# Attention value products issued as two half-width bursts per step, one behind each pair of score products

### What does this kernel compute?

```python
def _L0_attn_ref(x, sin, cos, w_qkv, b_qkv, w_proj, b_proj):
    ...
    b, n, c = x.shape
    qkv = (x @ w_qkv + b_qkv).reshape(b, n, 3, H, DH).transpose(2, 0, 3, 1, 4)
    q, k, v = (qkv[0], qkv[1], qkv[2])
    prefix = n - sin.shape[-2]
    q = jnp.concatenate([q[:, :, :prefix, :], _rope_apply(q[:, :, prefix:, :], sin, cos)], axis=-2)
    k = jnp.concatenate([k[:, :, :prefix, :], _rope_apply(k[:, :, prefix:, :], sin, cos)], axis=-2)
    scale = 1.0 / jnp.sqrt(jnp.asarray(DH, dtype=x.dtype))
    attn = jnp.einsum('bhqd,bhkd->bhqk', q, k) * scale
    attn = jax.nn.softmax(attn, axis=-1)
    out = jnp.einsum('bhqk,bhkd->bhqd', attn, v)
    out = out.transpose(0, 2, 1, 3).reshape(b, n, c)
    return out @ w_proj + b_proj
x = L0_attn_x
x = x + 0.5 * _L0_ffn_ref(_layernorm(x, axis=-1), ...)
x = x + _L0_attn_ref(_layernorm(x, axis=-1), ...)
x = x + 0.5 * _L0_ffn_ref(_layernorm(x, axis=-1), ...)
```

### What does the change do?

The value products of a step, four of 512 query columns, become eight of 256. The first four (columns 0 to 255) are issued right behind score pair 0, the second four (columns 256 to 511) right behind score pair 1. Maximum 2 and maximum 3 then stand side by side at the end of the step. Only the first half waits for the exponentials, and only the second one signals the step as summed. The four products of the first half at u == 0 carry the start flag.

```diff
--- before.py
+++ after.py
@@ -1192,6 +1192,7 @@
                 block = scope.enter_context(nc.Block())
                 HALFS = 2 * KT
                 MS = 4 * KT
+                VC = CHUNK // 2
 
                 def maxima_of(x, u):
 
@@ -1300,18 +1301,22 @@
                                                    hq[r // 2][SIDE * e:SIDE * e + MROWS, c:c + CHUNK], start=True, stop=True)
                         ins.then_inc(scored, 1)
 
-                    def values(x, u, r):
-
-                        pe.wait_ge(exped, HALFS * x + 2 * u + 2)
-                        if u == 0:
-                            pe.wait_ge(v_ready, x // 2 + 1)
-                            wait(pe, o_out, x)
+                    def values(x, u, r, part):
+
+                        if part == 0:
+                            pe.wait_ge(exped, HALFS * x + 2 * u + 2)
+                            if u == 0:
+                                pe.wait_ge(v_ready, x // 2 + 1)
+                                wait(pe, o_out, x)
+                        cols = slice(part * VC, (part + 1) * VC)
                         for e in range(2):
                             for g in range(2):
                                 j = 2 * e + g
-                                ins = nc.tensor.matmul(pO[32 * j:32 * (j + 1), :], vh[r // 2][:, u, e, :], pt[u % RING][:, g, e, :],
-                                                       start=(u == 0), stop=(u == KT - 1))
-                        ins.then_inc(summed, 1)
+
+                                ins = nc.tensor.matmul(pO[32 * j:32 * (j + 1), cols], vh[r // 2][:, u, e, :], pt[u % RING][:, g, e, cols],
+                                                       start=(u == 0 and part == 0), stop=(u == KT - 1), skip_group_check=True)
+                        if part:
+                            ins.then_inc(summed, 1)
 
                     for t in range(EARLY, LEAD):
                         maxima(0, t, 0, 0, 4)
@@ -1327,21 +1332,23 @@
                                         pe.wait_ge(inited, 1)
                                     pe.wait_ge(m_rows[r % 2], MROW_LOADS * (x // 2 + 1))
                                 scores(x, u, 0, r)
-
+                            if real and u:
+                                values(x, u - 1, r, 0)
+                            elif real and not (isinstance(x, int) and x == 0):
+                                values(x - 1, KT - 1, (r - 1) % CYCLE, 0)
                             if exists(h):
                                 maxima(h, t, mr, 0, 2)
                             if real:
                                 scores(x, u, 1, r)
+                            if real and u:
+                                values(x, u - 1, r, 1)
+                            elif real and not (isinstance(x, int) and x == 0):
+                                values(x - 1, KT - 1, (r - 1) % CYCLE, 1)
                             if exists(h):
-                                maxima(h, t, mr, 2, 3)
-                            if real and u:
-                                values(x, u - 1, r)
-                            elif real and not (isinstance(x, int) and x == 0):
-                                values(x - 1, KT - 1, (r - 1) % CYCLE)
-                            if exists(h):
-                                maxima(h, t, mr, 3, 4)
+                                maxima(h, t, mr, 2, 4)
                     run(pe, body)
-                    values(UNITS - 1, KT - 1, CYCLE - 1)
+                    for part in range(2):
+                        values(UNITS - 1, KT - 1, CYCLE - 1, part)
 
                 @block.scalar
                 def _(act):
```

### Where does the old version spend its time?

The page is one execution under the profiler, slowest core; times in us unless marked ns, Lnnn a source line. Parts: engine busy times, 40 slices in busy tenths (PEclk is TensorE's granted clock), DMA queues, the critical chain, the costliest instruction groups (busy, mean ns, idle before and its releaser), DMA issues. The chain is left out here.

```text
span 2497.1 us, 39367 instructions
## 1 busy us (share of the span) xinstructions
PE 2136.3 (86%) x12753; PEld 1207.3 (48%) x12753; DVE 1956.5 (78%) x3742; ACT 1257.1 (50%) x1333; POOL 517.0 (21%) x484
## 2 busy tenths in 40 slices
PE   4279996787999999999999999999999995649997
PEld 4279995443333333333333333333333324549997
DVE  5466674887899998998998998998999936746665
ACT  2132322210677776776776776776777781223222
POOL 5734343662000000000000000000000003634443
PEclk9999998985899999999999999998999997769999
DMA  7533445232000000000000000000000013414442
GB/s 256 192 103 93 90 111 150 103 130 90 3 33 7 34 31 24 17 31 27 14 31 32 9 34 32 6 35 31 6 34 33 12 39 116 165 53 115 114 95 40
DMA packets 99283, 160.67 MB, mean 64 GB/s; under 512 B 15524, under 2 KB 70116, under 8 KB 95972
## 3 DMA queue, kind: packets, MB, share of 16 engines
q1 hardware_dynamic: 78980, 124.35, 14.7%
q0 software_dynamic: 17664, 27.41, 5.7%
q10 hardware_dynamic: 2464, 6.60, 0.7%
HBM read 94.15 MB, written 67.85 MB: 65 GB/s over the span
## 5 line engine op out<-in xcount | busy, mean ns | idle before, releaser
L1374 DVE TENSOR_REDUCE mx<-pM 128x1 f32<-128x512 f32 x2032 | 1261.8, 682 | 138.8 <-PE pM L968 123.5
L1361 ACT ACTIVATE pt<-pS 128x1024 f32<-128x1024 f32 x1024 | 995.5, 1021 | 448.7 <-PE pS L1299 448.2
L968 PE MATMUL pM<-hk,hq 48*128 48x512 f32 x2032 | 774.4, 465 | 71.5 <-DVE mx L1374 35.6
L968 PEld LDWEIGHTS pM<-hk,hq 48*128 48x128 f32 x2032 | 352.2, 191 | 758.9 <-DVE mx L1374 723.2
L1299 PE MATMUL pS<-hq,hk 50*128 50x512 f32 x2048 | 627.1, 432 | 15.7 <-issue 13.0
L1312 PE MATMUL pOv<-pt,vh 128*32 128x512 f32 x4096 | 558.8, 618 | 0.7 <-ACT pt L1361 0.7
L1299 PEld LDWEIGHTS pS<-hq,hk 50*128 50x128 f32 x2048 | 316.2, 189 | 43.9 <-ACT pt L1361 24.1
L1429 POOL CAST mp<-mx 128x16 fp32r<-128x16 f32 x32 | 6.3, 197 | 1380.5 <-DVE mx L1382 1380.5
L854 ACT ACTIVATE hfe<-pHe,b1ce 128x640 f32<-128x640 f32 x128 | 101.5, 794 | 346.4 <-PE pHe L805 182.3
L1312 PEld LDWEIGHTS pOv<-pt,vh 128*32 128x32 f32 x4096 | 81.2, 108 | 133.4 <-issue 112.4
L577 POOL DMA_INDIRECT slots<-rowsr,destr x128 | 127.6, 997 | 50.4 <-issue 37.1
(11 more groups left out here) (159 smaller groups left out, 2760.0 us busy)
## 6 DMA issues: line engine op xcount, KB each, us to landing
W<-L_ffn_w SPq DMA_DIRECT2D x32, 1024.0 KB, 8.0
qk_parts<-spl SPq DMA_DIRECT2D x32, 512.0 KB, 2.8
XEe<-slots SPq DMA_DIRECT2D x16, 645.0 KB, 4.3
hq<-qk_parts SPq DMA_DIRECT2D x32, 256.0 KB
hk<-qk_parts SPq DMA_DIRECT2D x32, 256.0 KB
attn<-oe SPq DMA_DIRECT2D x64, 128.0 KB
slots<-empty ACTq DMA_DIRECT2D x8, 645.0 KB, 11.7
XR<-L_attn_x SPq DMA_DIRECT2D x8, 512.0 KB, 5.5
```

The costliest lines, as they stand in the source:

```text
L968: return nc.tensor.matmul(bank, q[r:r + QROWS, t * P:(t + 1) * P], k[r:r + QROWS, j * CHUNK:(j + 1) * CHUNK], start=True, stop=True)
L1361: nc.scalar.activation(pt[u % RING][:, g], pS[:, g], ACT.Exp, scale=DH ** -0.5).then_inc(exped, 1)
L1374: nc.vector.tensor_reduce(out=mx4[q][:, s:s + 1], in_=pM[:, bank[s], :], axis=AX.X, op=ALU.max).then_inc(m_reduced, 1)
```

### How fast was the old version?

| | |
|---|---|
| median of 3 runs | 2501.86 us (2486.95 to 2503.55) |
| the profiled execution | 2499.26 us, span 2497.1 us |
| TensorE (PE) busy | 2136.3 us, 86% |
| TensorE weight loads (PEld) | 1207.3 us, 48% |
| VectorE (DVE) busy | 1956.5 us, 78% |
| ScalarE (ACT) busy | 1257.1 us, 50% |
| 1300 to 1600 us, inside the attention | PE 281.03, DVE 266.49, ACT 207.85 us of 300, granted clock 0.97 |

### Did it help?

The edit saved 1.1% of the run time.

The kernel took 2473.46 us in the median of 7 runs (2454.16 to 2497.25), against 2493.93 us for the kernel before, measured beside it. The ratio is 0.9889 with a 95% interval of 0.9852 to 0.9926. The profiled execution took 2454.16 us and is the quickest of the seven, so its trace shows 45 us of gain (span 2452.0 against 2497.1). That difference is part of what has to be explained.

A forecast was written before the change was run, and what follows sets the result against it. A loop of score tile, reduction, freed bank and whole value burst was taken to bound each step at 2.70 us. A step of 2.61 us saves 0.09 times 512, 46 us off 2502, giving 2456 us, range 2395 to 2540.

The forecast's parts named there:

- a closed chain: In each attention step, score tile, reduction, next tile and value burst form a loop: 0.54 + 0.74 + 0.43 + 0.99 = 2.70 us.
- the new step at 2.61 us: Attention step after the change, down from 2.70 to about 2.61 us, limited by TensorE and VectorE in turn.
- 0.09 x 512 = 46 us: Forecast gain over the attention's 512 steps: 0.09 us each, 46 us off 2502.
- VectorE's own floor: VectorE's four score tile reductions in a step, 0.63 us each, need 2.52 us.
- about 0.3 us more TensorE work a step: Added turn and half bursts in each step, bringing TensorE itself to some 2.5 to 2.7 us.
- A half burst took 0.57 us, as estimated: Half of the value products in a step, estimated at about 0.57 us, not half of 0.99.
- The strongest way to the other side: Doubled turns and earlier exponential waits outweigh the removed stall: 2.8 us a step, about 2553 us; slower by over 1%: 0.24.
- earlier waits for the exponentials: The first half burst waits earlier for exponentials of 1.02 us each, with expected slack of only 0.1 to 0.2 us.
- the 2456 forecast: Predicted time of the whole changed kernel: 2456 us, range 2395 to 2540.

### Why was the prediction right in direction and range, and where its sum was off?

In the attention TensorE issues, in each of 512 steps, score products whose row maxima VectorE takes, score products for ScalarE's exponentials, and one burst of value products. Sixteen steps make a unit. A unit is called undisturbed where no jump of the loop falls into it.

- **What bound the kernel: right.** The prediction read a closed chain out of one step: the score tile issued behind the values, its reduction on VectorE, the next tile into the freed bank, the whole value burst of 0.99 us, 2.70 us in all, with VectorE idle for 0.22 us of it. Runs confirm that this chain sets the step. With the burst left whole but moved ahead of two score tiles, the chain measured 1.28 + 0.66 + 0.99 = 2.93 us and the unit rose from 43.97 to 47.8 us at full clock. With the burst halved but left in place, the unit stayed at 44.0 us and the kernel at 1.0001 of its time. Halving alone brought nothing and moving the whole burst cost time; the gain came with halves that stand apart. Whether the side-by-side place of the last two score tiles is needed as well no run shows.

- **The main cause of the gain.** With half a burst between the pairs of score tiles, VectorE starves far less. It ran ten tiles in 6.35 us without a gap, its idle time in an undisturbed unit fell from 3.3 to 1.1 us, and the unit from 43.97 to 42.08 us. That would be 31 x 1.89 = 59 us over the attention.

- **The step's length: a mis-sized term.** The prediction put the new step at 2.61 us, limited by TensorE and VectorE in turn, and so the gain at 0.09 x 512 = 46 us. The step measured 2.51 us, the 2.52 us that the prediction had named as VectorE's own floor. Its term of about 0.3 us more TensorE work a step was too large. A half burst took 0.57 us, as estimated, so two halves apart take 1.14 us where the two together take 1.00, and the added turns are 0.14 us. TensorE had the room for them once it no longer waited on VectorE. They show where there are no maxima to hide behind: in the last unit the old order takes about 2.0 us a step (three steps' value bursts at 2039.81, 2041.66 and 2043.82), and the new one 2.19 us (1995.41 to 1997.60).

- **Work once a unit, which had no term.** Per step the unit gained 1.89 / 16 = 0.12 us and not 0.19. VectorE has about 1 us of other work in each unit, which before fell in good part into its idle time. VectorE is busy 41.0 of the 42.1 us of a unit now. That the prediction's 0.09 us lies near the 0.12 is partly luck: the step was put too long, and this work was left out.

- **The end of the attention, which had no term.** From VectorE's last mark of a unit to the last copy out of the value bank it took 47.1 us after the change and 43.0 before, so 4 us went back there.

- **The missing term: the clock behind the loop's jumps.** The sum multiplied one step by 512 and left out the five places where the loop jumps back. There TensorE stands still (2.59 us at one of them before the change, 3.58 us after it), the granted clock falls to 0.50, the lower of its two levels, 1.2 GHz, and the unit takes 48 to 60 us after the change. In the profiled execution the five jump units took 252.5 us before and 252.4 us after, so they gained nothing. In another execution of the changed kernel they took 263.8 us. The changed order stands still about 1 us longer at each jump, is slower at the half clock (4.32 us a step against 4.16), and stayed there longer in all: 65 and 92 us behind the five jumps in two traces, against 51 us before. At single jumps it stayed longer (23.9 us against 10.3) or shorter (6.8 against 13.6). Its whole runs went from 2454 us at a mean clock of 0.932 to 2476 us at 0.919.

- **The proof that this is where much of the rest went.** With the loop written out there is no jump, and the clock is 1.00 from 700 to 1885 us. The kernel before then took 2460.4 us and the changed one 2420.3 us. The lead is 40.1 us, a ratio of 0.984 in place of 0.989, where with the loop it was 20.5 us by the medians and 27.7 by the means. So a third to a half of those 40 us was given back behind the jumps. Of what is left between 40 and 59 us, 4 us are the end of the attention, and another 4 are one late dip of the clock, in a unit that took 52.2 us with the changed order and 47.9 with the old. Written out, the undisturbed unit also gains a little less, from 43.88 to 42.09 us. The remainder is not traced. The Trainium skill, page "Runtime: NRT & Kernel Launch", section "Instruction fetch mechanics", says that a taken branch to a target outside the loaded instructions must wait for a fetch: "Branching breaks sequential prefetch." The trace agrees in that the wait is put down to issue and is gone without the jump. That the wait is the fetch itself no run here shows.

- **The strongest way to the other side** was that turns and earlier waits for the exponentials would bring the step to 2.8 us and the kernel to 2553 us. It did not come: the first half did wait for the exponentials (402 such waits from 700 to 2000 us), but from the score pair to the values it was 0.36 us in the median with such a wait and 0.34 us without one, and VectorE ran ten tiles on end without a gap.

- **The total** of 2473 us lies 17 us over the 2456 forecast, and that this is so little is luck. The gain was put at 46 us and came out at 20.5 by the medians. The step was better than assumed, the jumps, the work once a unit and the end of the attention had no term, and the median before came out at 2494 us where the sum began at 2502.

- **What stays open.** Why the changed order stays longer at the half clock is not settled. An order that differs from it only in putting the third score tile ahead of the second half never left it in the attention, and took 3483 us with a clock of 0.50 there. One of 25 runs of the unchanged kernel took 3074 us at a mean clock of 0.571, so the order is not the only thing that plays in. No run here tells why, and the step of that other order at full clock is unknown.

### What carries over to other kernels?

When an engine in the shadow of another idles a little in each step, follow the chain over its buffers in the timeline: a long burst between two tiles that share a bank sits on that chain whole, and cutting it in two and spreading the parts takes about half of it off, down to where the other engine's own work sets the step (here from 2.70 to 2.51 us). Don't multiply a step by the number of steps before asking what a loop's jump costs: read the interval that holds the jump, and the granted clock behind it. Here writing the loop out was worth 32 us before the change and, across two rounds of runs, 53 us after it. Each is more than the change itself brought with the loop in place.

### What did the runs show of the hardware?

- TensorE stayed at its lower clock for different times behind a jump of the loop: 6.8 to 13.6 us with the old order, 6.8 to 34 us with the new one in two traces. With one score tile moved it was there before the attention began and stayed for more than 2400 us, in all four runs at nearly the same time. One of 25 runs of the unchanged kernel also had a mean clock of only 0.571. TensorE counts as busy for 30.00 of 30 us in such a stretch at 0.50, so a full busy share on the page is no sign of a full clock.
- A fall of the clock came right behind a short idle time: TensorE had idled 1.20 us before its next value burst took 1.08 us in place of 0.64. In another trace the same 1.20 us at the same place was followed by no fall.
- Eight value products of 256 columns (16 records) took the same 1.07 us as four of 512 (8 records) while they stood together. Only the separation by other products cost something, about 0.14 us a step.
